# A mixer stage's tail: spectra stored by another queue, transforms in pieces, norms with fewer GpSimd operations

## The chip, the cores and the metric

The kernel runs on all 8 cores of one Trainium2 chip, each with its own copy of the program and no traffic between cores. A core has TensorE (PE), VectorE (DVE), ScalarE (ACT), GpSimd (POOL) and the sync engine SP, which only issues DMAs; each takes its list in order, and semaphores join them. The metric is the device time in microseconds of the slowest core.

## The reference

Two layers over `x` of 2 x 32 images of 128 x 128. Layer 0 is a Fourier attention block (spectral convolutions, a projection, then a mixer of two spectral convolutions with instance norms) followed by a causal convolution with 16 filters of length 8192 over the pixels in order as tokens. Layer 1 is a resampling convolution and a mixture of experts. The change touches the mixer and what feeds the causal convolution:

```python
attention = _inorm(projd + xa, norm_g[1], norm_b[1])
an = _inorm(attention, norm_g[2], norm_b[2])
m = _fno_layer(an, wM0, wM0s, bM0s, (H, W), (norm_g[3], norm_b[3]), act=True)
m = _fno_layer(m, wM1, wM1s, bM1s, (H, W), (norm_g[4], norm_b[4]), act=False)
output = _inorm(m, norm_g[5], norm_b[5]) + attention
...
t = t + _L0_ffn_ref(_ln_t(t), L0_ffn_sigma, L0_ffn_phi, L0_ffn_M_u, L0_ffn_M_phi_plus, L0_ffn_M_phi_minus, L0_ffn_log_weights, L0_ffn_gumbel)
```

The last function multiplies the tokens' Fourier transform by those of the filters, transforms back and sums over filters with the `M_phi` matrices.

## The kernel before

A core computes the 32 images of its batch through the mixer, and from there on the 8 images that are its own. `stage_project` makes the mixer's input and half of the first two norms (`FirstNorms`), `stage_mixer` runs the mixer, and `stage_stu_filter` the causal convolution. A barrier of all engines stands between stages.

**The mixer's slots.** The images go in 8 steps of 4 through two convolutions, so 16 steps, each a chain of TensorE, ScalarE and VectorE, one step per slot `t`. Every engine walks through the 33 slots with its own list of what it does at `t`. Norms and the tail work on 4 parts of 8 images; `at(t, offset)` gives the part j with 2j + offset = t. `n4` and `n5` are the norms behind the two convolutions, `n6` the last instance norm, `ln` the row norm in front of the tokens.

**A norm** (`PartNorm`, L1071 on) runs over four engines: VectorE takes statistics and squares, TensorE sums over partitions into PSUM (`moments`), VectorE copies three values per image out (`fold`, L1114), GpSimd makes the variance in six small operations (L1121 to L1126), ScalarE the root (L1131), VectorE its reciprocal (`invert`), and GpSimd one Newton step, gain and shift (`finish`, L1140 to L1154). `link` makes an operation wait for the one before it on the same engine. `RowNorm` needs no sums over partitions: 8 operations in `variance` (L1165 to L1172), 6 in `finish`. `FirstNorms.finish2` ends with L1216 to L1221. Constants of the first norms for images 0 to 15 are made in `stage_project`, the others at the mixer's start, where `norm_in` of VectorE and ScalarE waits for them.

**The tail.** For part j: `residual` and its statistics (VectorE, slot 2j + 18), `ln`, `tokens` (ScalarE for parts 0 to 2 at 2j + 20, VectorE for part 3 at slot 27), then SP stores the tokens (`store_tokens`, L1470) and loads them back as 64 rows of 2048 (`load_blocks`, two transfers, L1477). `block_highs` (ScalarE, slot 2j + 23, L1704) and a subtraction (VectorE, slot 2j + 25, L1625) split them into a high and a low half; TensorE multiplies by `segment_dft` in four pieces of 512 columns, three matmuls each (slot 2j + 24). `store_spectra` (ScalarE, slot 2j + 25) copies the four pieces from PSUM (L1712) and issues four stores of 32 rows to `xt_d` (L1717, 256 KB each, in runs of 1 KB). In slot 30 ScalarE writes `k.own` (L1756). After all `load_blocks`, SP waits per part for its stores and loads the first 8 of 32 rows (`QG` of `NQ`) back into `stu.x_first` (L1486).

**The next stage.** SP loads eight tables of `g_d` (L2230). ScalarE rounds table pieces (`take`, L2301) and `x_first` (L2307) to their high halves, VectorE makes the low ones (L2337, L2344), and TensorE runs 16 steps of filter and mixing matmuls.

## Time and profile before

| | us |
|---|---|
| median of 3 runs | 750.01 (748.78 to 753.91) |
| the profiled execution, slowest core | 750.62 |
| its span, first to last instruction (core 3) | 748.8 |
| spans of the eight cores | 734.4 to 748.8 |
| PE / DVE / ACT / POOL busy on core 3 | 546.4 / 494.3 / 367.6 / 206.9 |
| mixer, from the barrier to the last SP issue | 225.3 to 395.6 |

A timeline row gives start, length, engine, line, operation, tiles and count, and in brackets how long the engine had been idle and who released it. A clock of 1.00 is TensorE's full 2.4 GHz, 0.50 is 1.2 GHz. SPq and ACTq rows are DMA issues: their length is the time that the queue took to accept them, not the transfer. A low busy share over the whole span says nothing of a stretch; each stretch is read by the wait that ends last in it.

### The profile page before, as it was taken

The page shows a single profiled execution, that of the slowest core. Times are in us where ns is not written, and L with a number is a line of the kernel's source. Part 1 is how long each engine was busy: PE and PEld are TensorE (multiplying, and loading weights), DVE is VectorE, ACT ScalarE, POOL GpSimd, SP SyncE. Part 2 cuts the span into 40 slices and gives each one's busy share as a digit, 9 for nine tenths or more (in the row PEclk, how much of TensorE's full clock was granted, in tenths as well). Part 3 has the DMA queues.
Part 4 walks back from the last instruction along what each step waited for, and adds up shares of the span by engine and source line. Part 5 has one row for each costly group of instructions (what it writes and reads, how often), then busy time and mean ns, then how long its engine had stood idle before and what let it go on. Part 6 is the DMA issues. An engine that isn't in the chain of part 4 may idle for free. (4 is left out here: it accounts for less than half of the span.)

```text
span 748.8 us, 9392 instructions; the slowest of 8 cores (734.4 to 748.8 us)
## 1 busy us (share of the span) xinstructions
PE 546.4 (73%) x2943; PEld 409.4 (55%) x2943; DVE 494.3 (66%) x1272; ACT 367.6 (49%) x804; POOL 206.9 (28%) x395
## 2 busy tenths in 40 slices
PE   0774637992846877730653999999999974999885
PEld 0542312220515756520433899999999963777663
DVE  5979797994644677687514887878878815322168
ACT  0344124331836768615544787877878722221043
POOL 0485477872465144466200000000000000000006
PEclk9997586997858889955556999999999975999967
DMA  6795484277830000003774535344253161000000
GB/s 174 207 272 181 97 185 101 57 171 131 234 85 2 1 1 1 1 1 96 187 189 125 170 96 161 99 129 131 90 143 115 46 127 43 1 0 1 0 1 28
DMA packets 78324, 72.64 MB, mean 97 GB/s; under 512 B 12049, under 2 KB 73425, under 8 KB 76354
## 3 DMA queue, kind: packets, MB, share of 16 engines
q1 hardware_dynamic: 72498, 65.15, 32.7%
q10 hardware_dynamic: 5200, 4.79, 2.8%
q0 software_dynamic: 576, 2.10, 1.0%
q8 instruction: 24, 0.39, 0.2%
q14 instruction: 26, 0.21, 0.1%
HBM read 56.17 MB, written 14.40 MB: 94 GB/s over the span
## 5 line engine op out<-in xcount | busy, mean ns | idle before, releaser
L2353 DVE TENSOR_TENSOR s_w_low<-s_psw,s_w_high 128x288 fp32r<-128x288 f32 (+1 forms) x256 | 106.3, 447 | 18.6 <-ACT s_w_high L2317 18.1
L2317 ACT ACTIVATE s_w_high<-s_psw 128x288 fp32r<-128x288 f32 (+1 forms) x256 | 100.9, 406 | 27.4 <-PE s_psw L155 26.2
L153 PE MATMUL s_psw<-s_t_high,s_x_high 128*128 128x288 f32 (+1 forms) x256 | 75.8, 296 | 18.7 <-DVE s_x_low L2344 18.5
L2337 DVE TENSOR_TENSOR s_t_low<-s_t_low,s_t_high 128x306 fp32r<-128x306 f32 (+1 forms) x128 | 59.1, 462 | 35.4 <-ACT s_t_high L2301 35.3
L154 PE MATMUL s_psw<-s_t_high,s_x_low 128*128 128x288 f32 (+1 forms) x256 | 75.3, 294 | 0.0
L155 PE MATMUL s_psw<-s_t_low,s_x_high 128*128 128x288 f32 (+1 forms) x256 | 75.1, 293 | 0.0
L2466 POOL MEMSET stu_me_low<- 128x24 f32 x4 | 0.3, 122 | 264.7 <-POOLq L2194 264.7
L2301 ACT ACTIVATE s_t_high<-s_t_low 128x306 fp32r<-128x306 f32 (+1 forms) x128 | 57.3, 448 | 25.1 <-DMA s_t_low<-g_d 15.2
L153 PEld LDWEIGHTS s_psw<-s_t_high,s_x_high 128*128 128x128 f32 x256 | 48.8, 191 | 25.6 <-DVE s_t_low L2337 20.3
L154 PEld LDWEIGHTS s_psw<-s_t_high,s_x_low 128*128 128x128 f32 x256 | 48.8, 190 | 5.3
L155 PEld LDWEIGHTS s_psw<-s_t_low,s_x_high 128*128 128x128 f32 x256 | 48.8, 191 | 0.0
L1500 DVE BATCH_NORM_STATS2 st<-s_f 128x6 f32<-128x128 f32 x96 | 20.4, 276 | 19.5 <-ACT s_f L1666 19.5
L1771 PEld LDWEIGHTS s_psa<-s_rows,s_xg 128*128 128x128 f32 x128 | 18.8, 222 | 22.1 <-ACT s_xg L1690 13.5
L1771 PE MATMUL s_psa<-s_rows,s_xg 128*128 128x128 f32 x128 | 20.6, 315 | 14.0 <-ACT s_xg L1690 9.5
L2749 POOL TENSOR_TENSOR s_part_b<-s_kept,s_g 128x512 f32<-128x512 f32 x2 | 3.0, 1512 | 100.5 <-DVE s_g L2677 100.5
L153 PE MATMUL s_acc<-s_w_high,stu_me_high 128*128 128x512 f32 x72 | 28.4, 395 | 0.8 <-DVE s_w_low L2353 0.8
L154 PE MATMUL s_acc<-s_w_high,stu_me_low 128*128 128x512 f32 x72 | 28.4, 395 | 0.0
L155 PE MATMUL s_acc<-s_w_low,stu_me_high 128*128 128x512 f32 x72 | 28.4, 395 | 0.0
L153 PE MATMUL s_acc<-s_w_high,stu_mo_high 128*128 128x512 f32 x68 | 26.8, 394 | 0.0
L154 PE MATMUL s_acc<-s_w_high,stu_mo_low 128*128 128x512 f32 x68 | 26.8, 394 | 0.0
L155 PE MATMUL s_acc<-s_w_low,stu_mo_high 128*128 128x512 f32 x68 | 26.8, 393 | 0.0
L1037 PE MATMUL s_psz<-s_y,prob_t 128*32 128x512 f32 x160 | 25.2, 637 | 1.4 <-DVE s_y L988 1.1
(454 smaller groups left out, 1515.4 us busy)
## 6 DMA issues: line engine op xcount, KB each, us to landing
s_t_low<-g_d SPq DMA_DIRECT2D x96, 153.0 KB
s_t_low<-g_d SPq DMA_DIRECT2D x32, 136.0 KB
xt_d<-xa ACTq DMA_DIRECT2D x16, 256.0 KB, 4.1
s_mload<-in_M_phi_plus SPq DMA_DIRECT2D x6, 512.0 KB, 8.5
s_mload<-in_M_phi_minus SPq DMA_DIRECT2D x6, 512.0 KB, 8.1
s_x_low<-xt_d SPq DMA_DIRECT2D x3, 1024.0 KB, 8.7
g_d<-big SPq DMA_DIRECT2D x2, 1120.0 KB, 7.1
acts<-in_x SPq DMA_DIRECT2D x4, 512.0 KB, 8.8
```

What stands on the lines that cost most here:

```text
L153: matmul(out, lhs[0], rhs[0], start=start, stop=False)
L154: matmul(out, lhs[1], rhs[0], start=False, stop=False)
L155: return matmul(out, lhs[0], rhs[1], start=False, stop=stop)
L1037: mm = pe.matmul(psz[at:at + T, nh, :], w[:, oc, :], product(n, j)[:, 512 * h:512 * h + 512], start=(oc == 0 and j < 2), stop=(oc == OCS - ...
L1500: ins = v.bn_stats(st[:, one, :], x[:, one, :])
L1771: mm = pe.matmul(ps_a[:, t % 2, j, :], xg[:, t % 2, j, :], rows[:, :], start=True, stop=True)
L2301: act.activation(tf[0][:, m % RING, 0:width], raw[:, m % RING, 0:width], ACT.Copy).then_inc(t_high, 1)
L2317: act.activation(spread(w[0], n, q, s), bank(n, q, s), ACT.Copy).then_inc(w_high, 1)
L2337: v.tensor_tensor(tf[1][:, m % RING, 0:width], raw[:, m % RING, 0:width], tf[0][:, m % RING, 0:width].bitcast(F32), ALU.subtract).then_inc ...
L2353: v.tensor_tensor(spread(w[1], n, q, s), bank(n, q, s), spread(w[0], n, q, s).bitcast(F32), ALU.subtract)\
L2466: p.memset(t[..., edge].bitcast(F32), 0.0).then_inc(padded, 1)
L2749: p.tensor_tensor(part_b[:, j, :, :], kept[:, j, 1, :, :], g1[:, j, 4:8].unsqueeze(2).broadcast_to([128, 4, HW]), ALU.mult)\
```

## The change

It has five parts. (1) GpSimd: the gain goes into the Newton step through two products made once, at the kernel's start (`norm_step`); `fold` on VectorE takes over four of the variance's six operations, reading PSUM; constants are folded in `RowNorm`; `n6` makes its bias for part 0 alone. (2) The tail's high halves, low halves and transforms go piece by piece of 512 columns. (3) The stores of the spectra go from ScalarE to SP, in two groups: rows 0 to 7 of each 32 (`xf_stored`), then rows 8 to 31 (`x_stored`), so eight transfers per part. Part 0's come ahead of the last tokens' store; the loads of `x_first` wait for the first group alone; SP waits for everything at the end. (4) `k.own` is written in slot 21. (5) In the next stage the halves of `x_first` come before the first two tables' on both engines. The diff, without most of its context and the declarations (`chunk(n)` is the slice of columns 512n to 512n + 511; `FirstNorms` gets `step2` in place of `gain2`):

```diff
@@ -393,6 +394,9 @@
+p.wait_ge(norm_loaded, 32)
+p.tensor_scalar(k.norm_step[:, 0, :], k.norm_g[:, :], -0.5, None, ALU.mult)
+p.tensor_scalar(k.norm_step[:, 1, :], k.norm_g[:, :], 1.5, None, ALU.mult)
@@ -1076,13 +1080,13 @@
-self.gain, self.shift = k.norm_g[:, n:n + 1], k.norm_b[:, n:n + 1]
-self.m3 = sb("m3", [128, NI, 3])
+self.step, self.shift = [k.norm_step[:, i, n:n + 1] for i in range(2)], k.norm_b[:, n:n + 1]
 self.steps = range(2, NS + 2, 2)
...
     (k.sem(f"s6_n{n}_{name}") for name in ("stats", "squared", "summed", "folded", "var", "root", "inv", "done"))
+self.kept = k.sem(f"s6_n{n}_kept")
@@ -1111,43 +1115,46 @@
-    v.tensor_copy(self.m3[:, self.part(j), :], self.sums(j).rearrange("p (i c) -> p i c", c=3)).then_inc(self.folded, 1)
+    g, sums = self.part(j), self.sums(j).rearrange("p (i c) -> p i c", c=3)
+    sq, mean2, m2 = (sums[:, :, c] for c in range(3))
+    v.tensor_copy(self.e[:, g], sq)
+    v.tensor_scalar(self.mean[:, g], mean2, 0.5, None, ALU.mult).then_inc(self.kept, 1)
+    v.wait_ge(self.kept, j + 1)
+    v.scalar_tensor_tensor(out=self.e[:, g], in0=m2, scalar=1.0 / HW, in1=self.e[:, g], op0=ALU.mult, op1=ALU.add)
+    v.scalar_tensor_tensor(out=self.y[:, g], in0=self.mean[:, g], scalar=1.0, in1=self.mean[:, g],
+                           op0=ALU.mult, op1=ALU.mult).then_inc(self.folded, 1)
 def variance(self, p, link, j):
     g = self.part(j)
-    sq, mean2, m2 = (self.m3[:, g, c] for c in range(3))
     p.wait_ge(self.folded, j + 1)
-    p.tensor_scalar(self.e[:, g], m2, 1.0 / HW, None, ALU.mult)
-    link(p.tensor_scalar(self.mean[:, g], mean2, 0.5, None, ALU.mult))
-    p.tensor_tensor(self.y[:, g], self.mean[:, g], self.mean[:, g], ALU.mult)
-    link(p.tensor_tensor(self.e[:, g], self.e[:, g], sq, ALU.add))
     link(p.tensor_tensor(self.e[:, g], self.e[:, g], self.y[:, g], ALU.subtract))
     p.tensor_scalar(self.veps[:, g], self.e[:, g], 0.0, 1e-5, ALU.max, ALU.add).then_inc(self.var_ready, 1)
+VARIANCES = 1.0
 def find_root(self, s, j):
     s.wait_ge(self.var_ready, j + 1)
-    s.activation(self.root[:, self.part(j)], self.veps[:, self.part(j)], ACT.Sqrt).then_inc(self.root_ready, 1)
+    s.activation(self.root[:, self.part(j)], self.veps[:, self.part(j)], ACT.Sqrt, scale=self.VARIANCES).then_inc(self.root_ready, 1)
 def invert(self, v, j):
     v.wait_ge(self.root_ready, j + 1)
     v.reciprocal(self.inv[:, self.part(j)], self.root[:, self.part(j)]).then_inc(self.inv_ready, 1)
-def newton(self, p, link, j, out, inv=None, veps=None):
+def newton(self, p, link, j, out, step, inv=None, veps=None):
     g = self.part(j)
...
     link(p.tensor_tensor(self.y[:, g], self.y[:, g], veps[:, g], ALU.mult))
-    link(p.tensor_scalar(self.y[:, g], self.y[:, g], -0.5, 1.5, ALU.mult, ALU.add))
+    link(p.tensor_scalar(self.y[:, g], self.y[:, g], step[0], step[1], ALU.mult, ALU.add))
     return p.tensor_tensor(out, self.y[:, g], inv[:, g], ALU.mult)
...
     p.wait_ge(self.inv_ready, j + 1)
-    link(self.newton(p, link, j, self.scale[:, g]))
-    ins = p.tensor_scalar(self.scale[:, g], self.scale[:, g], self.gain, None, ALU.mult)
+    ins = self.newton(p, link, j, self.scale[:, g], self.step)
@@ -1157,26 +1164,25 @@
+VARIANCES = 0.25
 def variance(self, p, link, j):
...
     p.wait_ge(self.stats, 2 * j + 2)
+    p.tensor_tensor(self.y[:, g], *half(2), ALU.add)
     link(p.tensor_tensor(self.e[:, g], *half(1), ALU.subtract))
-    link(p.tensor_tensor(self.y[:, g], *half(2), ALU.add))
+    p.tensor_scalar(self.y[:, g], self.y[:, g], 4.0 / HW, 4e-5, ALU.mult, ALU.add)
     link(p.tensor_tensor(self.e[:, g], self.e[:, g], self.e[:, g], ALU.mult))
-    link(p.tensor_scalar(self.e[:, g], self.e[:, g], 0.25, None, ALU.mult))
-    link(p.tensor_scalar(self.y[:, g], self.y[:, g], 1.0 / HW, 1e-5, ALU.mult, ALU.add))
     p.tensor_tensor(self.veps[:, g], self.e[:, g], self.y[:, g], ALU.add).then_inc(self.var_ready, 1)
     link(p.tensor_tensor(self.mean[:, g], *half(1), ALU.add))
-    link(p.tensor_scalar(self.mean[:, g], self.mean[:, g], 0.5, None, ALU.mult))
 def finish(self, p, link, j):
     g = self.part(j)
     p.wait_ge(self.inv_ready, j + 1)
-    link(self.newton(p, link, j, self.scale[:, g]))
+    link(self.newton(p, link, j, self.scale[:, g], (-0.5 * self.VARIANCES, 1.5)))
     link(p.tensor_tensor(self.y[:, g], self.mean[:, g], self.scale[:, g], ALU.mult))
-    p.tensor_scalar(self.bias[:, g], self.y[:, g], -1.0, None, ALU.mult).then_inc(self.done, 1)
+    p.tensor_scalar(self.bias[:, g], self.y[:, g], -0.5, None, ALU.mult).then_inc(self.done, 1)
@@ -1212,8 +1218,7 @@
-link(self.newton(p, link, j, self.a_s[:, g], self.inv2, self.veps2))
-link(p.tensor_scalar(self.a_s[:, g], self.a_s[:, g], self.gain2, None, ALU.mult))
+link(self.newton(p, link, j, self.a_s[:, g], self.step2, self.inv2, self.veps2))
@@ -1478,13 +1484,33 @@
+def store_spectra(j, first, last, stored):
+    u, n = j % 2, last - first
+    sp.wait_ge(x_copied, 4 * j + 4)
+    for h in range(2):
+        for c in range(2):
+            row = 2 * NQ * h + NQ * c + first
+            sp.dma_start(sub(a["xt_d"], (((2 * j + c) * HB + HB // 2 * h) * NQ + first) * ROW, [[ROW, n], [NQ * ROW, HB // 2], [1, ROW]]),
+                         xt[u][row:row + n, :].rearrange("q (p f) -> q p f", f=ROW)).then_inc(stored[u], 16)
+def load_first(j):
+    sp.wait_ge(xf_stored[j % 2], 64 * (j // 2 + 1))
+    sp.dma_start(stu.x_first[32 * j:32 * j + 32, :, :, :].rearrange("p q s d -> p (q s d)"),
+                 sub(a["xt_d"], j * 32 * NQ * ROW, [[NQ * ROW, 32], [1, QG * ROW]])).then_inc(stu.x_first_loaded, 16)
 for j in range(PARTS):
+    if j == PARTS - 1:
+        store_spectra(0, 0, QG, xf_stored)
+        store_spectra(0, QG, NQ, x_stored)
     store_tokens(j)
     load_blocks(j)
-for j in range(PARTS):
-    sp.wait_ge(x_stored[j % 2], 64 * (j // 2 + 1))
-    sp.dma_start(stu.x_first[32 * j:32 * j + 32, :, :, :].rearrange("p q s d -> p (q s d)"),
-                 sub(a["xt_d"], j * 32 * NQ * ROW, [[NQ * ROW, 32], [1, QG * ROW]])).then_inc(stu.x_first_loaded, 16)
+for j in range(1, PARTS):
+    store_spectra(j, 0, QG, xf_stored)
+    store_spectra(j, QG, NQ, x_stored)
+    load_first(j - 1)
+load_first(PARTS - 1)
+for u in range(2):
+    sp.wait_ge(x_stored[u], 128)
@@ -1561,8 +1587,8 @@
-ins = v.tensor_scalar(un[j][:, i, :], k.x[:, OWN * j + i, :], ln.mean[:, o], ln.scale[:, o],
-                      ALU.subtract, ALU.mult)
+ins = v.tensor_scalar(un[j][:, i, :], k.x[:, OWN * j + i, :], ln.scale[:, o], ln.bias[:, o],
+                      ALU.mult, ALU.add)
@@ -1620,9 +1646,11 @@
-v.wait_ge(ub_high, j + 1)
 high, low = ub[j % 2]
-v.tensor_tensor(low[:, :], blocks[j], high[:, :].bitcast(F32), ALU.subtract).then_inc(ub_ready, 1)
+for n in range(4):
+    v.wait_ge(ub_high, 4 * j + n + 1)
+    v.tensor_tensor(low[:, chunk(n)], blocks[j][:, chunk(n)], high[:, chunk(n)].bitcast(F32), ALU.subtract)\
+     .then_inc(ub_ready, 1)
@@ -1636,9 +1664,9 @@
-for norm, offset, shifted in ((n4, 6, True), (n5, 14, False), (n6, 17, True)):
+for norm, offset, shifted in ((n4, 6, PARTS), (n5, 14, 0), (n6, 17, 1)):
     for j in at(t, offset):
-        norm.finish(p, link, j, shifted)
+        norm.finish(p, link, j, j < shifted)
@@ -1699,23 +1727,19 @@
-    if j >= 2:
-        s_.wait_ge(dft_done, 4 * (j - 1))
-    s_.activation(ub[j % 2][0][:, :], blocks[j], ACT.Copy).then_inc(ub_high, 1)
-def store_spectra(j):
+    for n in range(4):
+        if j >= 2:
+            s_.wait_ge(dft_done, 4 * (j - 2) + n + 1)
+        s_.activation(ub[j % 2][0][:, chunk(n)], blocks[j][:, chunk(n)], ACT.Copy).then_inc(ub_high, 1)
+def keep_spectra(j):
     u = j % 2
     if j >= 2:
         s_.wait_ge(x_stored[u], 64 * (j // 2))
+        s_.wait_ge(xf_stored[u], 64 * (j // 2))
     for n in range(4):
         s_.wait_ge(dft_done, 4 * j + n + 1)
-        s_.activation(xt[u][:, 512 * n:512 * n + 512], dft_bank(n), ACT.Copy).then_inc(x_copied, 1)
-    s_.wait_ge(x_copied, 4 * j + 4)
-    for h in range(2):
-        for c in range(2):
-            first_row = 2 * NQ * h + NQ * c
-            s_.dma_start(sub(a["xt_d"], ((2 * j + c) * HB + HB // 2 * h) * NQ * ROW, [[ROW, NQ], [NQ * ROW, HB // 2], [1, ROW]]),
-                         xt[u][first_row:first_row + NQ, :].rearrange("q (p f) -> q p f", f=ROW)).then_inc(x_stored[u], 16)
+        s_.activation(xt[u][:, chunk(n)], dft_bank(n), ACT.Copy).then_inc(x_copied, 1)
@@ -1751,11 +1775,11 @@
-if t == CONVS + 14:
+if t == CONVS + 5:
     for i in range(OWN):
         s_.activation(k.own[:, i, :], k.x[:, i, :], ACT.Identity, bias=own_bias[:, i:i + 1])
 for j in at(t, 25):
-    store_spectra(j)
+    keep_spectra(j)
@@ -1801,12 +1825,12 @@
-pe.wait_ge(ub_ready, j + 1)
 for n in range(4):
+    pe.wait_ge(ub_ready, 4 * j + n + 1)
     if j:
         pe.wait_ge(x_copied, 4 * j + n - 3)
     passes(pe.matmul, dft_bank(n), [t_[:, :] for t_ in dft],
-           [t_[:, 512 * n:512 * n + 512] for t_ in ub[j % 2]]).then_inc(dft_done, 1)
+           [t_[:, chunk(n)] for t_ in ub[j % 2]]).then_inc(dft_done, 1)
@@ -2300,11 +2324,11 @@
-take(0, 0)
-take(0, 1)
 act.wait_ge(stu.x_first_loaded, 16 * SEGS)
 for part_ in FIRST_PARTS:
     act.activation(xs[0][:, 0, part_, :, :], stu.x_first[:, part_, :, :], ACT.Copy).then_inc(first_high, 1)
+take(0, 0)
+take(0, 1)
@@ -2337,12 +2361,12 @@
-low(0, 0)
-low(0, 1)
 for n, part_ in enumerate(FIRST_PARTS):
...
      .then_inc(first_ready, 1)
+low(0, 0)
+low(0, 1)
```

## Rows read from the trace of the kernel before

**Rows 1.** Busy time by stretch, core 3; the clock is the last but two column.
```profile
373.00:388.00 15.00, 10.91 (x24) 7.53 (x24) 2.65 (x2) 8.09 (x18) 0.00 (x0) 0.50 0.69 180
```

**Rows 2.** Timeline of GpSimd (POOL): start us, us, engine line, operation, [idle before <-releaser].
```profile
222.00 0.33 POOL L1216 TENSOR_SCALAR s_n_as<-s_n_as,norm_g 128x16 f32<-128x16 f32 x1
222.42 0.22 POOL L1217 TENSOR_TENSOR s_n_cs<-s_n_scale,s_n_as 128x16 f32<-128x16 f32 x1
...
223.65 0.33 POOL L1221 TENSOR_SCALAR s_n_cb<-s_n_y,norm_b 128x16 f32<-128x16 f32 x1
```

**Rows 3.** Timeline of VectorE (DVE), where it waits, folds and makes a low half.
```profile
239.44 4.22 DVE L1508 TENSOR_SCALAR s_xg<-xa,s_n_cs,s_n_cb 128x128 f32<-128x128 f32 x2 [3.42 <-POOL s_n_cb L1221]
...
308.95 0.18 DVE L1114 COPY s_n_m<-s_psm 128x24 f32<-128x24 f32 x1
...
334.96 0.18 DVE L1114 COPY s_n_m<-s_psd 128x24 f32<-128x24 f32 x1 [1.14 <-PE s_psd L1109]
...
352.76 2.21 DVE L1552 SCALAR_TENSOR_TENSOR acts<-s_f,s_n_scale,acts 128x128 f32<-128x128 f32 x8 [1.48 <-POOL s_n_bias L1154]
...
356.46 2.26 DVE L1625 TENSOR_TENSOR s_ub_low<-s_m,s_ub_high 64x2048 fp32r<-64x2048 f32 x1
```

**Rows 4.** Timeline of ScalarE (ACT): stage start, and the square roots of `n4`.
```profile
225.41 1.65 ACT L1674 ACTIVATE s_xg<-xa,s_n_cb,s_n_cs 128x128 f32<-128x128 f32 x4 [5.92 <-PEq L251]
...
255.78 0.21 ACT L1131 ACTIVATE s_n_root<-s_n_veps 128x8 f32<-128x8 f32 x1 [0.24 <-POOL s_n_veps L1126]
...
270.40 0.21 ACT L1131 ACTIVATE s_n_root<-s_n_veps 128x8 f32<-128x8 f32 x1 [3.34 <-POOL s_n_veps L1126]
...
281.56 0.21 ACT L1131 ACTIVATE s_n_root<-s_n_veps 128x8 f32<-128x8 f32 x1
```

**Rows 5.** Timeline of GpSimd in the variance of `n4`, part 1.
```profile
266.89 1.05 POOL L1121 TENSOR_SCALAR s_n_e<-s_n_m 128x8 f32<-128x8 f32 x1 [8.45 <-DVE s_n_m L1114]
...
268.39 1.35 POOL L1124 TENSOR_TENSOR s_n_e<-s_n_e,s_n_m 128x8 f32<-128x8 f32 x1
```

**Rows 6.** Timeline of GpSimd in the last norms.
```profile
348.38 0.21 POOL L1165 TENSOR_TENSOR s_n_e<-st 128x8 f32<-128x8 f32 x1 [0.65 <-DVE st L1500]
...
350.60 0.20 POOL L1140 TENSOR_TENSOR s_n_y<-s_n_inv 128x8 f32<-128x8 f32 x1
...
356.62 2.18 POOL L1165 TENSOR_TENSOR s_n_e<-st 128x8 f32<-128x8 f32 x1 [2.27 <-DVE st L1500]
```

**Rows 7.** Timeline of ScalarE in the tail (ACTq: DMA issues of ScalarE).
```profile
364.99 4.05 ACTq L1717 DMA_DIRECT2D xt_d<-xa  x4
...
384.08 2.44 ACT L1756 ACTIVATE own<-acts,s_own_bias 128x128 f32<-128x128 f32 x8 [3.66 <-issue]
...
388.48 3.59 ACTq L1717 DMA_DIRECT2D xt_d<-xa  x4
```

**Rows 8.** Timeline of the sync queue (SPq) in the tail.
```profile
364.71 0.38 SPq L1470 DMA_DIRECT2D u_d<-s_z  x1
369.10 1.61 SPq L1477 DMA_DIRECT2D s_m<-u_d  x2
373.53 22.05 SPq L1486 DMA_DIRECT2D stu_x_first<-xt_d  x4
397.14 5.56 SPq L2230 DMA_DIRECT2D s_t_low<-g_d  x8
```

**Rows 9.** DMA view of 388.5 to 395.2 us: 40 slices, and ScalarE's queue q10 (packets, MB, share).
```profile
GB/s 293 0 245 342 98 116 141 183 202 202 220 190 183 171 43 73 190 196 190 196 202 165 147 134 245 300 312 300 281 275 251 202 208 196 208 183 183 74 0 0
...
q10 hardware_dynamic: 1088, 1.05, 62.6%
```

**Rows 10.** DMA view of 430 to 448 us, while only tables of `g_d` are loaded.
```profile
DMA packets 1566, 1.69 MB, mean 94 GB/s; under 512 B 88, under 2 KB 1564, under 8 KB 1564
```

**Rows 11.** Timeline of all engines at the start of the next stage.
```profile
402.36 0.46 ACT L2301 ACTIVATE s_t_high<-s_t_low 128x306 fp32r<-128x306 f32 x1 [13.91 <-DMA s_t_low<-g_d]
...
405.04 0.58 PE L153 MATMUL s_psw<-s_t_high,s_x_high 128*128 128x288 f32 x1 [18.52 <-DVE s_x_low L2344]
```

More of the change, by code:

```diff
@@ L230, in __init__ @@
         self.norm_b = self.sb("norm_b", [128, 6])
+        self.norm_step = self.sb("norm_step", [128, 2, 6])
     def batch_images(self, ctx):
@@ L1187, in __init__ @@
         sb = lambda name: k.sb(f"s6_n2_{name}", [128, NI], ctx=ctx)
-        self.gain2, self.shift2 = k.norm_g[:, 2:3], k.norm_b[:, 2:3]
+        self.step2, self.shift2 = [k.norm_step[:, i, 2:3] for i in range(2)], k.norm_b[:, 2:3]
         self.steps = NS // 2, NS
@@ L1439, in stage_mixer @@
         first.ps = ps_m
+        chunk = lambda n: slice(512 * n, 512 * n + 512)
         dft_bank = lambda n: ps_d[:, n, :] if n < 2 else ps_a[:, n - 2, :, :].rearrange("p i w -> p (i w)")
@@ L1456, in stage_mixer @@
         dft_done, x_copied = k.sem("s7_dft_done"), k.sem("s7_x_copied")
-        x_stored = [k.sem(f"s7_x{n}_stored") for n in range(2)]
+        xf_stored, x_stored = ([k.sem(f"s7_{name}{n}_stored") for n in range(2)] for name in ("xf", "x"))
         block = ctx.enter_context(nc.Block())
```

## The prediction, made before the result was known

> **What bounds the kernel now.** I read the core list (all eight cores show the same stages, 734.4 to 748.8 us; core 3 is the slowest and all rows are its), the busy time by stretch, then each engine's timeline from 216 to 406 us, where the edits lie, and last the DMA view of two short stretches. The reader is to see that no engine is full there: in the tail, 373 to 388 us, TensorE is busy for 10.91 us, the others for 8.09 and less, and TensorE's granted clock is 0.50 (its 1.2 GHz level), so that 12 of its 24 matmuls take 5.45 us [rows 1]. What counts is which wait ends last.
>
> In four places it is GpSimd. It works until 223.98 while ScalarE has waited 5.92 us for the stage barrier [rows 2, 4]. VectorE waits 3.42 us for the constants of the second norm at 239.44 [rows 3]. ScalarE waits 3.34 us at 270.40 for GpSimd's variance, of which two operations took 1.05 and 1.35 us where others take 0.2 [rows 4, 5]. At 352.76 VectorE's last residual waits for GpSimd [rows 3], which ran 8 operations of the row norm (348.38 to 350.60) and then 7 of `n6` [rows 6]. Elsewhere in the loop the square root does not wait (281.56) [rows 4].
>
> In the tail the order of ScalarE's list sets the end: four stores of a part hold it 4.05 and 3.59 us, and the last part's copies come only after `own` at 384.08 [rows 7]. SP sees the last store down at 395.3 (its load of 0.3 us ends at 395.58), leaves, loads the filter tables at 397.14, and they land at 402.36; TensorE starts at 405.04, behind four high halves on ScalarE and the first low half [rows 8, 11].
>
> **GpSimd's operations.** A chained one costs 0.42 us with a pointer scalar [rows 2], 0.28 without (8 operations in 2.22 us) [rows 6]. `first.finish` and `finish2` lose one pointer operation each. For half 0, `finish2` ends the stage: 0.42. For half 1 both lie ahead of 239.44: 0.84. `variance` falls from 6 to 2. At 270.40 the new `fold` ends near 267.3, the subtraction may be blocked by VectorE until 268.3 as the old one was, and the variance is ready at 268.65: 1.75 less [rows 4, 5]. The part before it waits 0.24 for the variance [rows 4], which goes as well. Bounds for the 1.75: nothing, and 2.4. Sum: 3.25 us. Other savings of the loop go into time in which ScalarE's table loads or copies end last. The two added products of the gains run at the kernel's start, while GpSimd waits for the gate inputs: nothing there, 0.7 if that cover were gone.
>
> **The price on VectorE.** `fold` becomes four operations and a wait on itself instead of one: 0.1 each by issue, 0.2 for the dependent pair, so 0.52 against 0.10; bounds 0.3 and 0.9 (four full 0.18 us operations and a wait). In the main loop each is followed by idle time of VectorE that takes in 0.42 us. In the tail, up to 349 us, it is in the path: five folds, the last at 334.96, come behind waits for TensorE's sums of up to 1.14 us [rows 3] and ahead of work that the next sum needs. Five times 0.42 is 2.1, and 0.1 for the sixth. Against that stands 352.76: the row norm's variance takes 6 operations, two of them unchained (1.35 instead of 2.22), and `n6.finish` 4 instead of 7 (1.06 instead of 2.13) [rows 6], so 1.95 less. The last residual starts 0.25 us later, and its statistics end at 356.7 instead of 356.46, on the clock of the kernel before, which I keep up to the sum.
>
> **Pieces of 512 columns.** VectorE's low half took 2.26 us in one [rows 3]; in four pieces the first is ready after about 0.6, so TensorE starts part 0 at 357.4, not 358.87, and ends at 362.9 (5.45 us, [rows 1]). GpSimd's next variance had its first operation held 2.18 us by that long one [rows 6]; with pieces it is free after 0.6 to 2.5. ScalarE reads the root at about 359.8, makes the high half of part 1 in four pieces (2.2 us, against 1.9) and copies part 0 until 364.3.
>
> **The stores move to SP.** ScalarE is free of about 14 us of issuing. But SP now issues eight stores of part 0 ahead of `store_tokens(3)`, which went out at 364.71 and whose copy back went out at 369.10 [rows 8]. Behind the stores on SP are: the last tokens' store, their load, thus the high half of part 3, behind that on ScalarE the copies of part 2, and behind these the last transform.
>
> How long does a part's store take? The last one was issued from 388.48 and was down at 395.3 [rows 7, 8]: 6.8 us, about 1.9 before data flow and 4.9 of data. Now the small packets: ScalarE's queue shows 1088 for a part's four stores, that is 1024 of 1 KB and 64 more, 16 to a store, while the table loads, whose outer count is 8, show 88 under 512 B for 1.69 MB, some 11 transfers, 8 each [rows 9, 10]. I take this as the number of DMA engines that share a transfer. The first-group stores (8 rows) then use 8 engines: half of their 256 KB goes on top, and the busiest engines carry 80 KB instead of 64. With the other 24 rows still on 16, 1.25 times 4.9 is 6.1; I take 6.0 us of data. Bounds: 4.9 if the engines are not the limit, and 7.4 if the stores of 24 rows are spread as badly as half way to 8 engines.
>
> The Trainium skill (DMA: Bandwidth & Descriptors, section on why a DMA increments its semaphore by 16) gives a rule: the engines used are the largest number up to 16 that divides the slowest dimension of both sides. The trace agrees for 8 and 32. By that rule 24 rows use 12 engines, the busiest carry 96 KB, and the sum would end at the second rival's time.
>
> With 6.0: part 0's data are down at 372.3, the tokens' at 373.9 (1.6 more), the load back at 378.2 (4.0 to 4.3 as before), ScalarE's high half of part 3 ends at 380.3, its copies of part 2 at 382.4, the last transform at 386.3 and its copy at 386.9. Part 1's stores keep the engines until 384.5, part 2's until 390.5, loads of earlier first groups 1.5 more, part 3's until 398.0; SP now waits for that, and leaves at 398.2 instead of 395.6: plus 2.6 us, the 0.25 among it. The first group apart saves nothing while SP waits for the rest. Cheap or free: moving `own` (ScalarE waits in slot 21) takes 2.4 us from ahead of the last copies, counted above.
>
> **The next stage.** The first group's halves now come before the tables' and are done while these are in flight: from the tables' landing TensorE needs one high (0.46) and one low piece (as long), 1.0 us, where it took 2.7 [rows 11]: 1.7 less. Nothing else in that stage changes.
>
> **Sum.** 750.62 (its own time, 0.6 above the median of 750.01) less 3.25, plus 2.6, less 1.7: 748.3 us.
>
> **Rivals.** (a) The stores cost no more than before (4.9 us of data), since memory and not the number of engines limits them. For it: the same stores went at 150 to 220 GB/s at first and near 300 later [rows 9], so something else held them at first. Then the load back lands at 377.1, the last copy is at 385.8, SP leaves at 394.8, 0.8 earlier: 744.9, and 743 if the tokens' store overtakes. (b) Slower: the stores of 24 rows use fewer engines too, 7.4 us of data a part. Three parts then queue behind the tokens' path, SP leaves at 403.5, plus 7.9: 753.6. Place: the store queue of 364 to 403 us; each us per part costs 3.8, so it outweighs all gains from 6.6 us on, and 1% needs 8.6. For it: the packet counts; against: at 300 GB/s an engine moved 19 GB/s [rows 9], and at that rate 96 KB take 5.2 us. (c) The change doesn't do what it says: the fewer operations of GpSimd are not in the path, as another wait ends with them, and only VectorE's and the stores' prices stay: 751.5.
>
> **Chances.** Forecast 0.40 (747 to 751), (a) 0.27, (b) 0.22, (c) 0.08, something else 0.03. Most is within 1%, about what a measurement of this kernel can tell from no change. The range goes from (a)'s 743 to a little over (b): 755. Faster by over 1% (under 742.5) needs (a) and quicker token traffic: 0.16; slower by over 1%: 0.08; within: 0.76.
>
> **What would show it.** Right: the mixer starts 0.4 us earlier, ScalarE's 3.34 us wait shrinks to about 1.6, the last residual starts about 3 us earlier than 352.76, TensorE's four transforms no longer wait for one long low half, SP's last load of the tokens goes out about 4.8 us after 369.10 less the 3.25, and TensorE starts 1.0 us after the tables land. Wrong: a part's stores down within 7 us of their issue (then (a)), or over 9 (then (b)); SP leaving the stage before 391 us; VectorE's folds over 0.9 us; ScalarE's wait unchanged (then (c)).

## The result and the profile after

The changed kernel took 754.2 us (median of 20 runs, 750.93 to 757.76) against 751.68 for the kernel before on the same chips: 1.0035 times as long, with a 95% interval of 1.0021 to 1.005. It became slower by 0.35%, some 2.6 us, where 1.7 us less than before was forecast (748.3 against the median of 750.01). The time lies in the range of 743 to 755, on the other side of no change. Some executions of either kernel fall into a slower state, in which the cores of a die show a lower granted clock; the ratios leave them out, and the one of whole parts on SP below rests on the two executions that are left.

The cores drift against each other by more than the change moves. So I read stretches of one core, and for the table at the end of the experiments the median of the eight cores' stretches. The core list of the changed kernel has core 5 as the slowest; core 3, from which all rows of before are, ends early here, and all rows of after below are its:

```profile
core 3: 736.8 us, clock 0.849
core 5: 752.5 us, clock 0.841
```

The sync queue in the tail, to be laid beside [rows 8]:

```profile
354.88 6.89 SPq L1493 DMA_DIRECT2D xt_d<-xa  x8
361.81 0.61 SPq L1476 DMA_DIRECT2D u_d<-s_z  x1
367.13 0.78 SPq L1483 DMA_DIRECT2D s_m<-u_d  x2
367.96 7.36 SPq L1493 DMA_DIRECT2D xt_d<-xa  x8
375.37 0.46 SPq L1498 DMA_DIRECT2D stu_x_first<-xt_d  x1
375.87 7.36 SPq L1493 DMA_DIRECT2D xt_d<-xa  x8
383.28 0.66 SPq L1498 DMA_DIRECT2D stu_x_first<-xt_d  x1
383.98 7.16 SPq L1493 DMA_DIRECT2D xt_d<-xa  x8
391.19 2.53 SPq L1498 DMA_DIRECT2D stu_x_first<-xt_d  x2
396.39 5.69 SPq L2254 DMA_DIRECT2D s_t_low<-g_d  x8
```

SP is busy issuing from 354.88 to 393.7 with one real gap, the 4.7 us in which it waits for the last tokens to land. Eight stores of a part hold it 6.9 to 7.4 us here, and 6.3 to 7.8 over all cores. ScalarE's timeline, to be laid beside [rows 4, 7, 11]:

```profile
220.58 1.65 ACT L1702 ACTIVATE s_xg<-xa,s_n_cb,s_n_cs 128x128 f32<-128x128 f32 x4 [5.93 <-PEq L252]
...
261.50 0.21 ACT L1139 ACTIVATE s_n_root<-s_n_veps 128x8 f32<-128x8 f32 x1 [0.77 <-POOL s_n_veps L1132]
...
350.51 0.21 ACT L1139 ACTIVATE s_n_root<-s_n_veps 128x8 f32<-128x8 f32 x1 [2.45 <-POOL s_n_veps L1177]
...
371.68 2.18 ACT L1733 ACTIVATE s_ub_high<-s_m 64x512 fp32r<-64x512 f32 x4 [9.70 <-DMA s_m<-u_d]
...
378.30 1.09 ACT L1742 ACTIVATE xa<-s_psd 128x512 f32<-128x512 f32 x2 [2.52 <-DMA xt_d<-xa]
379.27 1.31 ACT L1742 ACTIVATE xa<-s_psa 128x512 f32<-128x512 f32 x2
...
400.16 0.46 ACT L2325 ACTIVATE s_t_high<-s_t_low 128x306 fp32r<-128x306 f32 x1 [1.09 <-DMA s_t_low<-g_d]
```

ScalarE, freed of the issuing, now idles 9.70 us for the last tokens. The last part's copies are done at 380.58, but SP turns to them at 383.98: the queue, not the work, is late. VectorE with its new folds [rows 3], and GpSimd's variance of `n4`, part 1 [rows 5]:

```profile
233.47 4.22 DVE L1534 TENSOR_SCALAR s_xg<-xa,s_n_cs,s_n_cb 128x128 f32<-128x128 f32 x2 [3.14 <-POOL s_n_cb L1226]
...
336.24 0.17 DVE L1120 COPY s_n_e<-s_psd 128x8 f32<-128x8 f32 x1 [1.14 <-PE s_psd L1113]
336.32 0.16 DVE L1121 TENSOR_SCALAR s_n_mean<-s_psd 128x8 f32<-128x8 f32 x1
336.51 0.17 DVE L1123 SCALAR_TENSOR_TENSOR s_n_e<-s_psd,s_n_e 128x8 f32<-128x8 f32 x1
336.60 0.16 DVE L1124 SCALAR_TENSOR_TENSOR s_n_y<-s_n_mean 128x8 f32<-128x8 f32 x1
336.67 0.20 DVE L1143 RECIPROCAL s_n_inv<-s_n_root 128x8 f32<-128x8 f32 x1
...
343.26 2.20 DVE L1578 SCALAR_TENSOR_TENSOR acts<-s_f,s_n_scale,acts 128x128 f32<-128x128 f32 x8 [0.59 <-POOL s_n_scale L1151]
```

```profile
260.89 0.24 POOL L1131 TENSOR_TENSOR s_n_e<-s_n_e,s_n_y 128x8 f32<-128x8 f32 x1 [8.45 <-DVE s_n_y L1124]
261.22 0.25 POOL L1132 TENSOR_SCALAR s_n_veps<-s_n_e 128x8 f32<-128x8 f32 x1
```

A fold holds VectorE 0.43 us (336.24 to 336.67) where it was 0.10. The last square root of the kernel before, which the stretches below start from or end at, was this one:

```profile
360.27 0.21 ACT L1131 ACTIVATE s_n_root<-s_n_veps 128x8 f32<-128x8 f32 x1 [2.70 <-POOL s_n_veps L1170]
```

From the start of the mixer (ScalarE's first `norm_in`, 225.41 and 220.58) to the last square root, core 3 needs 129.93 us instead of 134.86. From there to SP's first filter table (397.14 and 396.39) it needs 45.88 instead of 36.87. On this core the part before the root gained 4.9, the tail lost 9.0.

### The profile page after: what moved, and what is told of

Its sections match the earlier page's. It is cut to its first block and busy times, and to the rows that moved or that the text cites. A ratio compares the mean times of both kernels' runs of the same rounds, so it can differ in the third digit from the quotient of the medians.

```text
span 752.5 us, 9401 instructions; the slowest of 8 cores (736.8 to 752.5 us)
## 1 busy us (share of the span) xinstructions
PE 542.4 (72%) x2943; PEld 404.8 (54%) x2943; DVE 498.4 (66%) x1326; ACT 367.4 (49%) x816; POOL 188.1 (25%) x311
```

## Experiments

Stretches named below are medians over the eight cores of one profiled execution; ratios are to the kernel before, with 95% intervals. Runs whose tail is the same differ in the stretch from the last root to the tables by up to 0.55 us, so less than that is read as nothing. Line numbers are each run's own. In the expectations, theory I puts the price on the number of stores that a queue issues, D on the data and their spread over DMA engines, and Q on SP's queue as such.

**The stores back on ScalarE.** On top of the change:

```diff
@@ block.sync
-                store_spectra(j, 0, QG, xf_stored)
-                store_spectra(j, QG, NQ, x_stored)
@@ keep_spectra, on ScalarE
+                s_.wait_ge(x_copied, 4 * j + 4)
+                for h in range(2):
+                    for c in range(2):
+                        row = 2 * NQ * h + NQ * c
+                        s_.dma_start(sub(a["xt_d"], ((2 * j + c) * HB + HB // 2 * h) * NQ * ROW, [[ROW, NQ], [NQ * ROW, HB // 2], [1, ROW]]),
+                                     xt[u][row:row + NQ, :].rearrange("q (p f) -> q p f", f=ROW)).then_inc(x_stored[u], 16)
```

> All of the change is kept except that ScalarE issues the four stores of a part again, 32 rows each, right after the part's copies. Taken over the medians of the eight cores, the stretch from the last square root to SP's first filter-table load was 36.9 us before and is 46.3 with the change. Theory I (SP's issuing of eight stores a part, 7.1 to 7.6 us in a row, is what fills the tail): the stretch falls to 33 to 35 us (36.9 less 2.4 of own, less about 1 of the pieces), and the time to 741 to 743. Theory D (the data of a part's stores fill the tail, whoever issues them; what costs is the spread of 8 and 24 rows over fewer DMA engines): the same fall, as the rows are again 32. Theory P (the pieces of 512 and the order around them cost, not the stores): the stretch stays above 40, the time above 748.

Ratio 0.9905 (0.987 to 0.9941). The stretch from the last square root to the tables fell from 46.25 to 35.37 us, a little over the 33 to 35 expected. The stores' move and their split, both taken out here, make the difference between a loss of 0.35% and a gain of 0.95%. Theory P falls; I and D are both fulfilled.

**Whole parts on SP, and halves of 16 rows.** These two separate the queue, the number of stores and the spread of the rows over DMA engines.

```diff
-                store_spectra(j, 0, QG, xf_stored)
-                store_spectra(j, QG, NQ, x_stored)
@@ whole parts
+                store_spectra(j, 0, NQ, x_stored)
@@ halves of 16
+                store_spectra(j, 0, NQ // 2, xf_stored)
+                store_spectra(j, NQ // 2, NQ, x_stored)
```

> SP stores each part in four stores of 32 rows instead of eight of 8 and 24; the rest of the change is kept. Theory I (a fixed price of about 0.9 us for each issue): SP holds 3.4 to 3.6 us a part instead of 7.1 to 7.6, the stretch from the last square root to the filter tables falls from 46.3 to about 36 us, the time to 743 to 745. Theory D (spread over DMA engines): SP's issues are held back by the rings less, 3.4 to 4.9 us a part, the same end. Theory Q (SP itself issues these packets half as fast as ScalarE, whatever the number of stores): 7 us a part stay, and the time stays within 1 us of the change's.

> As the change, but each part is stored as rows 0 to 15 and rows 16 to 31 of each block instead of 0 to 7 and 8 to 31: still eight stores and the same bytes and packets. Theory I (price by the issue): eight issues still hold SP 7.1 to 7.6 us a part, and the time stays within 1 us of the change's. Theory D (price by the packets of the busiest engines: 8 rows on 8 engines and 24 rows on 12 give 96 packets an engine for a part, 16 rows on 16 engines give 64): SP is held two thirds as long, 4.7 to 5 us a part, the stretch from the last square root to the filter tables falls by 7 to 9 us, the time to 745 to 747.

Whole parts: 0.9883 (0.9837 to 0.993), stretch 35.24. Halves of 16: 0.9995 (0.9968 to 1.0022), stretch 44.05. The sync queue of core 3 with whole parts, then with halves:

```profile
365.20 3.43 SPq L1493 DMA_DIRECT2D xt_d<-xa  x4
...
373.17 2.95 SPq L1493 DMA_DIRECT2D xt_d<-xa  x4
```

```profile
371.32 6.29 SPq L1493 DMA_DIRECT2D xt_d<-xa  x8
...
379.11 6.81 SPq L1493 DMA_DIRECT2D xt_d<-xa  x8
```

The same 1 MB of a part, in the same packets of 1 KB, holds SP 3 to 3.5 us in four stores and 6.3 to 6.8 in eight with rows spread evenly. So of the 11.0 us between the change and whole parts, 2.2 are the uneven rows (46.25 to 44.05) and 8.8 the number of stores. Theory Q is refuted, and D keeps a fifth. Theory I was not met to the letter either: halves should have stayed within 1 us of the change, and by the ratios are 3.0 us faster. The spread itself is visible in the page's count of packets, of the change and of the run with halves; the kernel before has 12049 under 512 B:

```profile
DMA packets 78388, 72.64 MB, mean 97 GB/s; under 512 B 12113, under 2 KB 73489, under 8 KB 76418
```

```profile
DMA packets 78580, 72.64 MB, mean 97 GB/s; under 512 B 12305, under 2 KB 73681, under 8 KB 76610
```

64 more, 16 a part, make 80 a part: 4 stores at 8 and 4 at 12. In halves of 16 rows it is 256 more, 128 a part, 8 stores at 16. The Trainium skill's rule (DMA: Bandwidth & Descriptors, on why a DMA increments its semaphore by 16), by which 24 rows use 12 engines, agrees with both counts.

The busy share of the DMA engines does not tell whether the price is one of the queue or one of the engines. The stretches' last two columns are this share and GB/s; first the change, then halves of 16, then whole parts:

```profile
380.00:390.00 10.00, 0.00 (x0) 0.00 (x0) 0.00 (x0) 0.58 (x1) 0.00 (x0) 0.50 0.62 148
```

```profile
386.40:393.30 6.90, 0.00 (x0) 0.00 (x0) 0.00 (x0) 0.00 (x0) 0.00 (x0) 0.50 0.83 172
```

```profile
360.00:370.00 10.00, 7.32 (x18) 5.12 (x16) 1.45 (x3) 2.42 (x5) 0.00 (x0) 0.50 0.79 211
```

They are means of 16 engines. In the change, by the counts above, the eight busiest engines carry 96 KB of a part where the mean is 64, so by this estimate their share could be 1.5 times 0.62, that is 0.93. Within the last part's stores (384 to 391 us, 40 slices, the busy share in tenths and GB/s), the rate falls to 47 GB/s while the share stays at 0.3 to 0.4 of all 16 engines, of which a store of 8 rows uses eight:

```profile
DMA  7659699947933333344444444433466666776855
GB/s 217 170 152 322 158 298 263 263 135 234 269 158 152 111 135 76 70 82 76 59 47 47 64 94 123 123 70 53 47 94 105 99 111 123 193 211 211 246 146 146
```

So the engines in use may be busy most of the time there, at a low rate. Whether more could pass with the same spread is told by the run with two queues below.

**Part 0's stores in SP's gap.** Only the order of SP's list is changed:

```diff
             for j in range(PARTS):
+                store_tokens(j)
                 if j == PARTS - 1:
                     store_spectra(0, 0, QG, xf_stored)
                     store_spectra(0, QG, NQ, x_stored)
-                store_tokens(j)
                 load_blocks(j)
```

> Only SP's order is changed: part 0's eight stores go out behind the last tokens' store and ahead of its load back, in the 4.9 us in which SP otherwise waits for that store to land. Theory S (SP is issuing without a break from the first store to the end, so the tail is the sum of its issues and of the one round trip it waits out): the idle 4.9 us are used, SP leaves 4 us earlier, the time is about 750. Theory T (what costs is that the last tokens are 7 us late, and with them the last high half and transform): ScalarE's last high half starts 4 us earlier, and the end the same 4 us or, if the stores' queue isn't in the path, more, to 747. Neither (the load back waits in the rings behind the stores' data): the last high half starts within 1 us of now, and the time stays.

Ratio 0.9993 (0.997 to 1.0015); the stretch fell by 2.4 us, to 43.85. The tokens left 4.44 us after the root, as before the change, but the eight stores then held SP 7.8 us on core 3 and up to 8.9 on core 0, so the load back followed 8.7 us behind. Theory S has the mechanism, and 2.4 of its 4 us came. Sending the tokens first doesn't repair the tail; T's 747 is refuted.

**The split alone, on ScalarE.** The kernel before, where each part's four stores become eight:

```diff
-                for h in range(2):
-                    for c in range(2):
...
+                for first, n in ((0, QG), (QG, NQ - QG)):
+                    for h in range(2):
+                        for c in range(2):
+                            row = 2 * NQ * h + NQ * c + first
+                            s_.dma_start(sub(a["xt_d"], (((2 * j + c) * HB + HB // 2 * h) * NQ + first) * ROW, [[ROW, n], [NQ * ROW, HB // 2], [1, ROW]]),
+                                         xt[u][row:row + n, :].rearrange("q (p f) -> q p f", f=ROW)).then_inc(x_stored[u], 16)
```

> The kernel before, with one thing changed: ScalarE stores each part in eight stores (rows 0 to 7, then 8 to 31) instead of four. Theory I (the number of stores is what costs, on any queue, about 0.9 us each once they follow one another): ScalarE is held 6.5 to 7.5 us a part instead of 3.3 to 4.1. The part issued last puts 3.5 us on the end, and each earlier one stands ahead of the next high half: the stretch from the last square root to the filter tables rises from 36.9 to 43 to 50 us, the time to 758 to 766. Theory Q (SP's queue is the slow one, the split is free): ScalarE is held 3.3 to 4.5 us a part, the time stays within 1 us of before.

Ratio 1.0221 (1.0187 to 1.0254), the largest effect of all. ScalarE's queue on core 3:

```profile
369.19 9.06 ACTq L1718 DMA_DIRECT2D xt_d<-xa  x8
...
382.21 7.67 ACTq L1718 DMA_DIRECT2D xt_d<-xa  x8
...
393.84 7.14 ACTq L1718 DMA_DIRECT2D xt_d<-xa  x8
...
405.42 7.16 ACTq L1718 DMA_DIRECT2D xt_d<-xa  x8
```

The stretch is 52.57 us, above the 43 to 50 expected, since each part's 3.5 to 5 us stand in full ahead of the next high half. So the split costs on ScalarE's queue too, and more: on SP part of it is hidden, as ScalarE goes on beside it.

**Two queues.** The change's eight stores, with the four of 8 rows issued by ScalarE and the four of 24 by SP:

```diff
@@ block.sync
-                store_spectra(j, 0, QG, xf_stored)
                 store_spectra(j, QG, NQ, x_stored)
@@ keep_spectra, on ScalarE
+                for h in range(2):
+                    for c in range(2):
...
+                                     xt[u][row:row + QG, :].rearrange("q (p f) -> q p f", f=ROW)).then_inc(xf_stored[u], 16)
```

> As the change, with the same eight stores of a part (8 and 24 rows), but ScalarE issues the four of 8 rows and SP the four of 24. Theory I (each store costs its queue 0.9 us, and two queues do this beside each other): each is held 3.5 to 4.5 us a part, the stretch from the last square root to the filter tables falls from 46.3 to 35 to 38 us, the time to 743 to 746. Theory D (what costs is the small spread over DMA engines, which is unchanged): the stretch stays above 42 us, the time above 749.

Ratio 0.9938 (0.9913 to 0.9963), stretch 38.77. Rows, bytes and spread are the change's, and 7.5 us are gone; that is a little over the 35 to 38 expected, and theory D, which asked for over 42, is refuted. SP's queue on core 3, then ScalarE's, then the busy share and GB/s while the last part's stores are issued:

```profile
369.14 4.18 SPq L1493 DMA_DIRECT2D xt_d<-xa  x4
...
378.06 3.93 SPq L1493 DMA_DIRECT2D xt_d<-xa  x4
```

```profile
366.26 2.77 ACTq L1745 DMA_DIRECT2D xt_d<-xa  x4
...
378.06 3.85 ACTq L1745 DMA_DIRECT2D xt_d<-xa  x4
```

```profile
384.10:388.20 4.10, 0.00 (x0) 0.00 (x0) 0.00 (x0) 0.00 (x0) 0.00 (x0) 0.50 0.71 206
```

With the same spread 206 GB/s pass where the change had 148, so the change was not held by the rate at which the engines can take these bytes.

The Trainium skill (DMA: Bandwidth & Descriptors, on issuing engines not being separate DMA queues) says that issuing from several engines saves only the sequencer's time for it, usually small beside the transfer. Here the second queue took 7.5 us off a tail of 46.25 with the transfers unchanged, which is not small; the measurement decides.

**The norms alone, and the old fold.** The first is the kernel before with the edits of the norm classes and nothing else. The second is the run with the stores on ScalarE, less the new fold:

```diff
@@ fold, on VectorE
-        v.tensor_copy(self.e[:, g], sq)
...
+        v.tensor_copy(self.m3[:, self.part(j), :], self.sums(j).rearrange("p (i c) -> p i c", c=3)).then_inc(self.folded, 1)
@@ variance, on GpSimd
+        p.tensor_scalar(self.e[:, g], m2, 1.0 / HW, None, ALU.mult)
+        link(p.tensor_scalar(self.mean[:, g], mean2, 0.5, None, ALU.mult))
+        p.tensor_tensor(self.y[:, g], self.mean[:, g], self.mean[:, g], ALU.mult)
+        link(p.tensor_tensor(self.e[:, g], self.e[:, g], sq, ALU.add))
```

> The kernel before with only the change's norms: fewer GpSimd operations, VectorE's four-operation fold, the gains folded into the step's constants. Stores, pieces, own and the order of the next stage's first copies are as before. If the gain from the mixer's start to the last square root (135.2 us before, 130.5 with the change) is all the norms', this shows 130 to 131 us there, 36.9 us from there to the filter tables and 6.8 from there to TensorE, and a time of 5 us under before, 0.993 of it. Rival: the pieces shortened that stretch too (GpSimd's blocked operation behind VectorE's long low half); then it shows 132 to 133 and the time is 0.996 of before.

> As the run with the stores back on ScalarE, but VectorE's fold is one copy again and GpSimd's variance six operations; the folded gains and the shorter row norm stay. Theory N (GpSimd's variance is in the path at the first activations, where ScalarE waited 3.34 us before and 0.77 now, and the folds' 0.33 us each, measured, cost 1.7 us over the five of the tail): the stretch from the mixer's start to the last square root rises from 130.5 to about 131.5 to 132.5 us, the time by 1 to 2 us against that run. Rival (the folds take as much as the variance gives): 130.5 within 0.5. Rival (the folds cost more than they give): under 130.

Norms alone: 0.9926 (0.99 to 0.9953), mixer's start to last root 130.33 us, as with the whole change (130.54): the gain is theirs, and the pieces have no part in it. With the old fold the stretch is 132.74, 2.2 us more than in the run it was taken from; the ratio, 0.9934 (0.9912 to 0.9955) against 0.9905, points the same way, but the intervals overlap. The 2.2 us have two parts: up to the second `n4` root the run with the new fold takes 41.91 us and the one with the old fold 44.50, and from there to the last root 88.61 and 87.79. So new fold and short variance together gain 2.6 us early and may cost 0.8 later, but there the two executions with all old norms differ by 0.9 (89.43 and 88.55), so the cost isn't shown. What is plain on all eight cores is ScalarE's wait at the second `n4` root: 3.33 to 3.48 us, against 0.77 to 1.96 in the run with the stores on ScalarE and in the change. On core 3:

```profile
273.04 0.21 ACT L1137 ACTIVATE s_n_root<-s_n_veps 128x8 f32<-128x8 f32 x1 [3.33 <-POOL s_n_veps L1130]
```

**No pieces.** The run with the stores on ScalarE, with one high half, one low half and one wait for each part:

```diff
-                for n in range(4):
-                    s_.activation(ub[j % 2][0][:, chunk(n)], blocks[j][:, chunk(n)], ACT.Copy).then_inc(ub_high, 1)
+                s_.activation(ub[j % 2][0][:, :], blocks[j], ACT.Copy).then_inc(ub_high, 1)
```

> As the run with the stores back on ScalarE, but the transforms' inputs are made in one piece of 2048 columns again. If the pieces let TensorE start about 1.5 us earlier at each part that waits for its low half, the stretch from the last square root to the filter tables rises from 35.4 to 36.5 to 38 us and the time by 1 to 3 us against that run. Rival (the pieces are hidden behind ScalarE's issuing, and only more operations): 35.4 within 0.5.

Ratio 0.9913 (0.9882 to 0.9944), stretch 35.59 against 35.37. The rival holds: the pieces can't be told from nothing.

**The next stage's order.** The change, with this swap on ScalarE, and the same of the low halves on VectorE:

```diff
+            take(0, 0)
+            take(0, 1)
             act.wait_ge(stu.x_first_loaded, 16 * SEGS)
...
-            take(0, 0)
-            take(0, 1)
```

> The changed kernel with one thing put back: in the next stage the filter tables' copies come ahead of the first group's. If the order is what shortened the time from SP's first filter-table load to TensorE's first matmul (6.81 us before, 4.58 with the change), it goes back to 6.3 to 6.8 us here, and the time is 1.7 to 2.2 us over the change's. Rival (the later end of the tail did it, with the first groups long loaded): it stays at 4.6 to 5.

Ratio 1.0084 (1.0054 to 1.0113), and 6.71 us from the tables' issue to TensorE's first matmul, against 4.58 and, before, 6.81. The order is worth 2.1 us.

**Better versions.** Whole parts with part 0's behind the last tokens' store, and the same with the last part shared between the queues:

```diff
+                store_tokens(j)
                 if j == PARTS - 1:
                     store_spectra(0, 0, NQ, x_stored)
-                store_tokens(j)
```

```diff
@@ store_spectra, on SP (ScalarE issues h = 1 of the last part after its copies)
-                for h in range(2):
+                for h in range(2 if j < PARTS - 1 else 1):
```

> As the run with whole parts on SP (four stores of 32 rows), but part 0's stores go out behind the last tokens' store and ahead of its load back. With four stores a part SP has idle time, and the last part's stores start when its copies are done, so the chain of the tokens sets the end: the tokens' store goes out 4.4 us after the last square root instead of 7.3, its load back 2.5 to 3 us earlier, the stretch to the filter tables falls from 35.2 to 32.5 us, and the time to 741. Rival (the load back waits for part 0's stores in the queue, as it did with eight stores there): the load lands at the same time as now, and the time stays at 744.

> As the run with whole parts on SP and part 0's behind the last tokens' store, but the last part's four stores are issued by two engines, two by SP and two by ScalarE, which is idle then. Theory I (the issues on one queue are in the path): SP holds 1.8 us instead of 3.5, the stretch from the last square root to the filter tables falls from 33.6 to about 32 us, and the time by 1.5 us. Theory D (the data of the last part are in the path, whoever issues them): 33.6 within 0.5.

0.9878 (0.9836 to 0.992) and 0.988 (0.9847 to 0.9912), stretches 33.59 and 32.88. Both moved the way expected, by 1.65 of 2.7 us and 0.7 of 1.6, the second hardly beyond what like runs differ by. In time they can't be told from each other, nor from whole parts alone. All three are 1.2% faster than before and about 1.5% faster than the change.

All stretches in one table (us; the root is the last square root, the tables SP's first load of them, PE TensorE's first matmul of the next stage):

| kernel | start to root | root to tables | tables to PE | PE to end | ratio |
|---|---|---|---|---|---|
| before | 135.19 | 36.89 | 6.81 | 337.99 | 1 |
| the change | 130.54 | 46.25 | 4.58 | 337.74 | 1.0035 |
| stores on ScalarE | 130.53 | 35.37 | 5.23 | 337.89 | 0.9905 |
| whole parts on SP | 130.60 | 35.24 | 5.22 | 339.79 | 0.9883 |
| halves of 16 | 130.99 | 44.05 | 4.58 | 339.18 | 0.9995 |
| stores in SP's gap | 130.00 | 43.85 | 5.07 | 338.47 | 0.9993 |
| split on ScalarE | 133.25 | 52.57 | 6.60 | 340.50 | 1.0221 |
| norms only | 130.33 | 36.34 | 6.22 | 336.08 | 0.9926 |
| whole, in the gap | 130.27 | 33.59 | 4.92 | 337.82 | 0.9878 |
| old fold | 132.74 | 35.34 | 5.19 | 337.15 | 0.9934 |
| no pieces | 130.24 | 35.59 | 4.97 | 338.56 | 0.9913 |
| order undone | 130.24 | 46.50 | 6.71 | 336.93 | 1.0084 |
| last part shared | 130.06 | 32.88 | 5.15 | 336.76 | 0.988 |
| two queues | 130.42 | 38.77 | 4.80 | 338.96 | 0.9938 |

The last stretch, which no edit touches, moves by up to 4.4 us between executions, so causes are read from the stretches and the size of an effect from the ratios. In the first column the eleven kernels with the new norms and fold give 130.0 to 131.0. The two with all old norms give 135.19 and, in the split, which touches nothing there, 133.25: the norms' gain in it is 2.7 to 4.7 us.

## Why the prediction was wrong, by its steps

**The step that failed is the price of a part's stores.** It took 6.0 us, as data: 4.9 us, times 1.25 for fewer DMA engines. SP's own time for eight issues was left at nothing, though [rows 7] already showed ScalarE held 4.05 and 3.59 us by four. Measured: SP is held 6.9 to 7.4 us by each part's eight, back to back, and sets the tail's length. Part 1's stores, issued from 367.96, were down when ScalarE's wait for them ended at 378.30, so after 10.3 us, where under 7 was the sign of rival (a) and over 9 that of (b). The tokens' store left 11.4 us after the root (median) instead of 4.44; the load back followed 5.4 us later, 8.0 us behind the old distance from the root, where 4.8 were forecast. Then came three parts, on core 3 7.2 to 8.1 us each with their loads. Root to tables grew by 9.4 us where 2.35 were forecast. The miss is 7.0 us, and at the prediction's own 3.8 us for each us per part it asks for 7.8 us a part in place of 6.0, about the pace measured. That one term outweighs everything else.

**Rival (b) had the time, 753.6, and the sign, but only a part of the cause.** Its mechanism, 24 rows on 12 engines, is real in the packet counts and worth 2.2 us; that its time came out is largely luck. The break-even that the prediction named, 6.6 us a part, was passed by way of the number of stores. Rival (a), that the stores cost no more, and (c), that GpSimd isn't in the path, are refuted; (c) by the norms alone.

**GpSimd's operations: right in kind, perhaps too small, one step wrong.** The barrier of the stage gave 0.3 for 0.42: from a root of the stage before (213.63) to ScalarE's start (225.41) core 3 took 11.78, now 11.49 (209.09 to 220.58). ScalarE's wait is still 5.93, for GpSimd now waits longer for a reciprocal, which stands behind VectorE's products:

```profile
213.72 1.21 DVE L2012 TENSOR_TENSOR s_mm<-s_mm,s_mload 128x1024 f32<-128x1024 f32 x1
214.96 0.25 DVE L1216 RECIPROCAL s_n_inv<-s_n_root 128x16 f32<-128x16 f32 x1
```

To VectorE's wait at 239.44 (now 233.47) the mixer gained 1.14 for 0.84. From there to the second `n4` root it gained 2.93 (30.96 to 28.03) for 1.99. The medians over the cores say less surely that it was too small: from the start to the second `n4` root 45.48 us before, 44.76 in the split (whose norms are the old ones too) and 41.88 now, so 2.9 to 3.6 for 2.83.

The step that was wrong is that VectorE would hold the first operation of the new variance as it had held the old one, until 268.3. Here is what VectorE did at these two places, before and after; beside it stand GpSimd's 1.05 us at 266.89 [rows 5] and its 0.24 us at 260.89, above:

```profile
266.73 1.12 DVE L1532 SCALAR_TENSOR_TENSOR s_f<-s_f,s_n_scale,s_m 128x128 f32<-128x128 f32 x4
```

```profile
260.72 1.13 DVE L1558 SCALAR_TENSOR_TENSOR s_f<-s_f,s_n_scale,s_m 128x128 f32<-128x128 f32 x4
```

Both times GpSimd began 0.16 or 0.17 us after VectorE, beside the same four operations. Before, its `TENSOR_SCALAR` took 1.05 us; now its `TENSOR_TENSOR` took 0.24 and the next one 0.25. It is so on all eight cores, and why the one is held and the other isn't, no run here shows. ScalarE's wait there is 0.77, where 1.6 was to be left.

**VectorE's folds: price nearly right, balance not settled.** 0.33 more each for the 0.42 taken. From the second `n4` root to the last residual (352.76, now 343.26) core 3 still gained 0.60, where 0.25 was to be lost. But the medians over the cores are 81.93 us before, 81.03 in the split and 81.59 now, so the two executions with old norms lie on both sides of it, and the sign isn't shown. Over the whole stretch from the start to the last root, the new fold and the two-operation variance gain, 2.2 us by the run with the old fold.

**Pieces of 512.** They start TensorE earlier, as described, and don't move the end. Nothing in the sum hung on them but the chain's times.

**The next stage.** Right: from the tables' landing to TensorE's first matmul 2.68 us before (402.36 to 405.04), 1.02 now:

```profile
401.18 0.61 PE L153 MATMUL s_psw<-s_t_high,s_x_high 128*128 128x288 f32 x1 [21.24 <-DVE s_t_low L2361]
```

**The sum again, with the medians of the one profiled execution of each:** 4.7 less for start to root (2.6 forecast: 0.84 and 1.99 less the folds' 0.25), 0.3 less for the barrier (0.42; this one is core 3's), 9.4 more for the tail (2.35), 2.2 less for the next stage (1.7), 0.3 less for the rest (nothing): plus 1.9, with 2.6 timed. The larger early gain, up to 2 us of it, hid part of the tail's miss. `own` was not moved alone, but up to the tables' load the norms alone and the run without pieces differ by it and by nothing else: 36.34 and 35.59 us, so it is worth some 0.75 us, little more than like runs differ by, and not its own 2.4. Not tried: a split that lets the next stage start on the first group.

## To carry to other kernels

Price a queue by the transfers that it must issue one behind another, beside the bytes: when they follow without a gap, read from the trace what a burst holds its issuer, for as many transfers as there will be. Cutting each transfer in two to have a part of the data sooner about doubled that here, and can pay only if somebody uses the first part before the rest is down; here SP waited for all of it. If transfers must be many, give them to two queues, and look for what stands behind them in each list: here the tokens of the last part.

## What was not expected of the hardware

In these bursts a store's hold on its queue hardly went by its size. The change's 32 stores on core 0 held SP 0.28 to 1.69 us each (in the line: shortest, median and longest in ns):

```profile
L1493 SPq DMA_DIRECT2D xt_d<-xa x32: 278/868/1687, 358.6 to 394.2; - x32
```

In bursts the mean was 0.9 us in the change (64 and 192 KB), 0.8 in halves (128 KB), 0.8 in whole parts (256 KB), and 0.9 to 1.1 for the split on ScalarE. With two queues, over all cores, the four stores of 64 KB held ScalarE 2.7 to 4.2 us and the four of 192 KB held SP 3.0 to 4.7. Why it is so, whether by something that admits only so many transfers at once or by a fixed cost of each on the DMA engines, no run here shows; two queues side by side each took little longer for four than one alone does (2.9 to 3.7 us with whole parts).

The other thing is GpSimd beside VectorE: the same four VectorE operations went with a GpSimd operation of 1.05 us before and of 0.24 now, as told above.
